# Edge sums of a graph attention layer: four weighted slots folded on VectorE before TensorE adds them, block records in bf16 pairs

## The chip, the cores and the metric

The kernel runs on one core of a Trainium2 chip. A core has TensorE (matrix products, results into PSUM), VectorE and ScalarE (elementwise work), GpSimd (here mostly the issuer of gathers) and SyncE (issuer of plain DMAs); they run side by side and meet at semaphores. The time is the device time of one launch in microseconds, median of three runs: 3198.76 us (3197.98 to 3199.24).

## The reference

One block of a graph transformer on 3125 nodes of width 256: a graph attention layer with its own feed-forward network, a polynomial self-attention ("mix"), and a mixture of eight experts. What the change touches is the sum over edges of the first. Cut to it:

```python
q = (feat @ Wq).reshape(N, H, D)            # N=3125 nodes, H=4 heads, D=64
k, v = (feat @ Wk).reshape(N, H, D), (feat @ Wv).reshape(N, H, D)
e = einsum('ehd,ehd->eh', k[src], q[dst]) / sqrt(H * D)   # 103125 edges, sorted by dst
ex = exp(e - segment_max(e, dst)[dst])
a = ex / segment_sum(ex, dst)[dst]
ft2 = segment_sum(v[src] * a[..., None], dst)
```

The mixer needs, for every head, sums of products of all pairs of 32 key features with the values, and then the same pairs of query features against those sums. It is independent of the edges, so the kernel runs both in one loop.

## The kernel before

**Stages.** A first stage normalises x and writes a table of keys and values (`kv_tab`), one of queries (`q_tab`), and a table of block records (`t3`). The second, `stage_edges_and_mix`, is the main loop and holds half of the time. `stage_merge` joins the partial sums by node; a feed-forward network and the experts follow.

**Edge tiles.** The sorted edges are cut into blocks of L = 8. A row of a tile is one block seen by one node: a node whose edges lie in several blocks has several rows, and a block that holds edges of several nodes stands in several rows. 126 tiles (`TILES`) of 128 rows hold them all; a row has eight slots, one for each edge of its block. Slots whose edge belongs to another node get a score of -1e30.

**Where a row finds its block** (`load_blocks`, `compare`, `find`, `settle`). SyncE loads 128 records of `t3`. VectorE's `compare(n)` makes a 128 x 128 matrix of zeros and ones (`later`: does the row stand at or behind the end of that block?). TensorE's `find(n)` multiplies it with the differences between consecutive records (three float32 products), which gives each row its eight sources and targets, its block number and its place among the nodes. VectorE's `settle(n)` turns this into indices. This runs ahead of the tile that uses it by AHEAD = 4 tiles.

**A tile's main work.** GpSimd gathers eight rows of `kv_tab` for each row of the tile, by eight indirect DMAs into a ring of four buffers (`ring`). `q_of_rows` copies the queries of the rows into PSUM by a product. VectorE multiplies keys and queries (`times_q`, two halves of four slots), adds up by head (`add_up`), masks (`keep_own`), takes the maximum (`top`) and subtracts it (`less_top`). ScalarE takes exponentials (`exps`), which stand behind each slot's values as a 65th column per head. Six of the eight slots are weighted on VectorE (`weigh(n, half)`, three slots each), slots 3 and 7 on ScalarE (`weigh_last`). TensorE adds the eight slots in PSUM by products with the identity (`sum_rows(n, half)`, 4 products of 128 x 260 in float32 each; a float32 product leaves two rows in the trace, so that a half is "x8"). I call those eight rows a burst. ScalarE copies the sum out (`keep_part`) and stores it.

**The mixer in between.** Each tile holds four steps c = 0 to 3, each with one mixer step (k = 0 to 8 of a tile of 125 nodes; eight heads and one step for the rest). In a step TensorE makes pair features (`bank_f`, line 1046 in the key half, line 1110 in the query half of the loop), ScalarE squares them (`phi`), and TensorE multiplies the squares (`bank_g`, line 1057 or 1118). I call a step with nothing else on TensorE a bare step. `mix_first` issues `bank_f`, `mix_last` issues `bank_g`; what the loop puts between them runs while ScalarE squares. Keys take tiles 0 to 58, queries the rest up to tile 118; the last seven tiles have no mixer work. In the key half line 1024 also projects the next nodes (`late`, 512 and 256 columns, once in nine steps).

**The order** is written out by hand, once for each engine. Each engine goes through its own queue in order and waits at semaphores. TensorE in iteration n: step 1 holds `q_of_rows(n+1)`, step 2 `sum_rows(n-1, 0)`, step 3 `sum_rows(n-1, 1)` and `find(n+5)`. VectorE: `times_q(n)` in step 0, `add_up(n)` in 1, `keep_own(n)`, `weigh(n-1)`, `top(n)`, `less_top(n)` in 2, `compare(n+5)` and `settle(n+4)` in 3. ScalarE: `keep_part(n-2)` in step 0, `exps(n)` and `weigh_last(n)` (eight instructions) in 3.

## Time and profile before

The profiled execution took 3198.07 us, of which 3196.2 us are the span from the first to the last instruction.

| | busy us | share | instructions |
|---|---|---|---|
| TensorE matmul | 2590.1 | 81% | 12877 |
| VectorE | 1714.0 | 54% | 4126 |
| ScalarE | 927.8 | 29% | 2801 |
| GpSimd | 1230.5 | 38% | 1283 |
| mean granted TensorE clock | 0.809 | | |
| `sum_ps<-val,ident` (line 1014), 2016 rows | 636.0 | | |

TensorE's clock has two levels in this trace, 1.00 (2.4 GHz) and 0.50 (1.2 GHz); a stretch with a mean of 0.82 had the full clock for 2 x 0.82 - 1 = 64% of it. A busy TensorE is not one at its peak: at the half clock the same rows take up to twice as long, and count as busy all that time. Idle time of an engine is put down to what ended it. Rows of busy time by stretch have, in this order, the stretch, its length, the busy us (and instructions) of TensorE's products, its weight loads, VectorE, ScalarE and GpSimd, then the granted clock, the share of the DMA engines and GB/s.

### The profile page before, as it was taken

The numbers are of one execution on the slowest core, as the hardware profiler recorded it, in microseconds if no ns is written. First come the engines' busy times: TensorE is split into PE (matmuls) and PEld (weight loads), VectorE is DVE, ScalarE is ACT, GpSimd is POOL, SyncE is SP. The second block draws the span as 40 slices with busy tenths as digits, with TensorE's granted clock in tenths as the row PEclk, the third lists the DMA queues.
The fourth block names the chain that finished last, engine by engine and source line by source line (L and its number), as shares of the span: only waits on it lengthen the run. The fifth ranks groups of instructions, "written<-read, shape, count | busy, mean of one in ns | idle before, by whom it ended". The sixth has DMA issues, their size and how long they took to land. (4 is left out here: it accounts for less than half of the span.)

```text
span 3196.2 us, 44614 instructions
## 1 busy us (share of the span) xinstructions
PE 2590.1 (81%) x12877; PEld 2038.5 (64%) x12877; DVE 1714.0 (54%) x4126; ACT 927.8 (29%) x2801; POOL 1230.5 (38%) x1283
## 2 busy tenths in 40 slices
PE   1367988989888999999999998667759940999996
PEld 0135767667676777777777777422238830888885
DVE  1436667666666666566565665744449971112111
ACT  0012434333343334334333343200025520222221
POOL 0006545555454555555455455533310016122221
PEclk8687888888888778778787787755569965999998
DMA  2236645555555656555555555622231023666664
GB/s 80 71 127 206 179 147 166 158 167 165 157 165 150 179 170 174 162 163 173 161 170 162 163 173 166 182 55 67 66 136 56 0 74 102 193 196 192 188 202 122
DMA packets 257056, 462.24 MB, mean 145 GB/s; under 512 B 51063, under 2 KB 176267, under 8 KB 256533
## 3 DMA queue, kind: packets, MB, share of 16 engines
q0 software_dynamic: 96256, 279.21, 31.0%
q1 hardware_dynamic: 139303, 160.68, 16.0%
q10 hardware_dynamic: 21294, 19.98, 1.8%
q8 instruction: 87, 1.43, 0.2%
q14 instruction: 116, 0.95, 0.1%
HBM read 401.48 MB, written 61.41 MB: 145 GB/s over the span
## 5 line engine op out<-in xcount | busy, mean ns | idle before, releaser
L662 POOL DMA_INDIRECT ring<-kv_tab,idx x1008 | 967.2, 960 | 1029.5 <-issue 714.6
L1014 PE MATMUL sum_ps<-val,ident 128*128 128x260 f32 x2016 | 636.0, 472 | 56.0 <-DVE val L760 55.2
L1014 PEld LDWEIGHTS sum_ps<-val,ident 128*128 128x128 f32 x2016 | 466.9, 240 | 167.1 <-DVE val L760 74.2
L731 DVE TENSOR_TENSOR prod<-ring,q_ps 128x1024 f32<-128x1024 f32 x252 | 302.0, 1211 | 13.5 <-DMA ring<-kv_tab,idx 13.5
L738 DVE TENSOR_REDUCE score<-prod 128x16 f32<-128x1024 f32 x252 | 300.9, 1208 | 0.0
L1118 PEld LDWEIGHTS bank_g<-g_acc,phi 124*125 124x125 f32 x1600 | 223.3, 213 | 72.1 <-ACT phi L968 67.7
L1057 PEld LDWEIGHTS bank_g<-v,phi 125*124 125x124 f32 x1600 | 216.3, 208 | 80.7 <-ACT phi L965 74.3
L1118 PE MATMUL bank_g<-g_acc,phi 124*125 124x33 f32 x1600 | 229.1, 291 | 40.0 <-ACT phi L968 40.0
L1057 PE MATMUL bank_g<-v,phi 125*124 125x33 f32 x1600 | 223.3, 287 | 46.6 <-ACT phi L965 25.0
L931 ACT ACTIVATE val<-ring,val 128x64 f32<-128x64 f32 x1008 | 253.7, 335 | 2.5
L965 ACT ACTIVATE phi<-bank_f 125x496 f32<-125x496 f32 x200 | 116.7, 584 | 450.7 <-PE bank_f L1046 450.2
L1867 POOL DMA_INDIRECT x_sum<-e_yw,to x64 | 99.7, 1558 | 379.3 <-DVE e_yw L1902 205.8
L1228 PE MATMUL step_ps<-scaled,hot 128*125 128x260 f32 x300 | 184.1, 717 | 71.4 <-DVE hot L1304 67.2
L760 DVE TENSOR_TENSOR val<-ring,val 128x768 f32<-128x768 f32 x252 | 238.8, 948 | 0.5 <-ACT val L922 0.3
L968 ACT ACTIVATE phi<-bank_f 124x500 f32<-124x500 f32 x200 | 117.3, 587 | 400.6 <-PE bank_f L1110 400.6
L1946 PE MATMUL e_h<-e_xT,e_w 128*128 128x256 f32 x1024 | 228.6, 382 | 0.0
L1962 PE MATMUL e_yps<-e_w,e_hT 128*128 128x256 f32 x1024 | 226.3, 379 | 0.9 <-issue 0.9
L1962 PEld LDWEIGHTS e_yps<-e_w,e_hT 128*128 128x128 f32 x1024 | 194.5, 190 | 27.7 <-issue 1.3
L1946 PEld LDWEIGHTS e_h<-e_xT,e_w 128*128 128x128 f32 x1024 | 193.7, 192 | 25.7 <-issue 0.3
L1919 ACT ACTIVATE e_hT<-e_h,small 128x256 f32<-128x256 f32 x256 | 107.5, 471 | 341.4 <-PE e_h L1946 341.4
L1898 DVE TENSOR_TENSOR e_y<-e_yps,e_b 128x512 f32<-128x512 f32 x32 | 22.1, 692 | 337.9 <-PE e_yps L1962 337.9
L1228 PEld LDWEIGHTS step_ps<-scaled,hot 128*125 128x125 f32 x300 | 74.1, 308 | 181.0 <-DVE hot L1304 177.0
(309 smaller groups left out, 3547.2 us busy)
## 6 DMA issues: line engine op xcount, KB each, us to landing
e_w<-L_ffn_W SPq DMA_DIRECT2D x64, 1024.0 KB, 5.5
parts<-part ACTq DMA_DIRECT2D x126, 130.0 KB, 3.8
loaded<-parts SPq DMA_DIRECT2D x126, 130.0 KB, 2.1
ring<-kv_tab,idx POOLq DMA_INDIRECT x1008, 3.9
q_win<-q_tab SPq DMA_DIRECT2D x126, 128.0 KB, 4.0
x_rows<-g_ring SPq DMA_DIRECT2D x16, 516.0 KB
xr<-x_rows SPq DMA_DIRECT2D x32, 258.0 KB, 5.5
kv_tab<-kv_t SPq DMA_DIRECT2D x25, 250.0 KB
```

Of the source, the lines that this page charges most:

```text
L662: pool.indirect_dma_start(out=ring[:, n % RING, e, :], out_offset=None, in_=t.kv_tab, in_offset=bass.IndirectOffsetOnAxis(ap=idx[n % 6][:, ...
L731: dve.tensor_tensor(prod[half][:, :, :], ring[:, n % RING, at, 0:F], bcast(q_ps[:, 0:F].unsqueeze(1), 128, L // 2, F), ALU.mult).then_inc( ...
L738: dve.tensor_reduce(score[:, at, :], prod[half][:, :, :].rearrange("p s (h d) -> p s h d", h=HG), AX.X, ALU.add).then_inc(reduced, 1)
L760: dve.tensor_tensor(val[n % 2][:, at, :, 0:DG], ring[:, n % RING, at, F:2 * F].rearrange("p s (h d) -> p s h d", h=HG), bcast(val[n % 2][: ...
L931: one = act.activation(val[n % 2][:, e, h, 0:DG], ring[:, n % RING, e, F + h * DG:F + (h + 1) * DG], ACT.Copy, scale=val[n % 2][:, e, h, D ...
L968: act.activation(phi_q, qf_ps, ACT.Square).then_inc(qphi_ready, 1)
L1014: mm = pe.matmul(rows_ps, t.ident[:, :], val[n % 2][:, e, :, :].rearrange("p h d -> p (h d)"), start=(e == 0), stop=(e == L - 1))
L1057: mm = pe.matmul(g_ps[:, b, :], phi_k[:, b * PB:(b + 1) * PB], v1[u % 2][:, k, :], start=True, stop=True)
L1118: mm = pe.matmul(y_ps[:, k, :], phi_q[:, b, :], x.g_acc[:, k, b, :], start=False, stop=(b == NPB - 1), skip_group_check=True)
L1228: pe.matmul(step_ps[n % 2][:, 0:FD], hot[n % 2][:, :], scaled[n % 2][:, :], start=True, stop=True).then_inc(step_ready, 1)
L1946: mm = pe.matmul(h_ps[:, b, :], w1[par][:, k, b * 128:(b + 1) * 128], xT[par][:, k, :], start=(k == 0), stop=(k == FC - 1))
L1962: mm = pe.matmul(y_ps[:, half, 0:F], hT[par][:, b, half * 128:(half + 1) * 128], w2[par][:, b, :], start=(b == 0), stop=(b == HB - 1))
```

## The change

Slots 0 to 3 are now weighted by one VectorE instruction, slots 4 to 7 by 16 ScalarE instructions instead of 8, four in each step. A new VectorE instruction, `fold`, adds slots 4 to 7 onto slots 0 to 3, and TensorE adds only four slots, one tile later than before. Block records are stored in bf16, each whole number as a multiple of 64 and a rest (both exact in bf16), `later` is bf16, and the row that stands for the first record comes from a second table by a DMA of its own; `find` is three bf16 products. The one-time work that builds the records grows.

```diff
@@ -364,25 +370,36 @@  (first projection stage, VectorE)
-                if u == 0:
-                    dve.wait_ge(edge_in, 12 * 16)
-                    dve.wait_ge(small_in, 6 * 16)
-                    for k in range(2):
-                        order(dve.tensor_copy(t3[:, :, k * L:(k + 1) * L], split(edges[k][0])))
-                elif u in (1, 2):
-                    k = u - 1
-                    order(dve.tensor_tensor(t3[:, :, PREV + k * L:PREV + (k + 1) * L], split(edges[k][1]), split(edges[k][0]), ALU.subtract))
+                if u < 2:
+                    k = u
+                    if k == 0:
+                        dve.wait_ge(edge_in, 12 * 16)
+                        dve.wait_ge(small_in, 6 * 16)
+                    for i in range(2):
+                        order(dve.tensor_scalar(high[i][:, :], edges[k][i][:, :], LOW, LOW, ALU.logical_shift_right, ALU.logical_shift_left))
+                        order(dve.tensor_tensor(low[i][:, :], edges[k][i][:, :], high[i][:, :], ALU.subtract))
+                    for c, part in ((k * L, high), (T3C + k * L, low)):
+                        order(dve.tensor_copy(stand[:, :, c:c + L], split(part[0])))
+                        order(dve.tensor_tensor(step_to[:, :, c:c + L], split(part[1]), split(part[0]), ALU.subtract))
...
@@ -668,7 +686,8 @@
-                sp.dma_start(blocks[n % 3][:, :], t.t3[ds(first, 128), :]).then_inc(blocks_in[n % 3], 16)
+                sp.dma_start(blocks[n % 3][1:128, :], t.t3[ds(first, 127), :]).then_inc(blocks_in[n % 3], 16)
+                sp.dma_start(blocks[n % 3][0:1, :], t.t3[ds(first + T3R, 1), :]).then_inc(blocks_in[n % 3], 16)
@@ -754,11 +773,18 @@
-            def weigh(n, half):
-                at = slice(half * L // 2, (half + 1) * L // 2 - 1)
+            def weigh(n):
                 dve.wait_ge(exp_ready, n + 1)
-                dve.tensor_tensor(val[n % 2][:, at, :, 0:DG], ring[:, n % RING, at, F:2 * F].rearrange("p s (h d) -> p s h d", h=HG),
-                                  bcast(val[n % 2][:, at, :, DG:DG + 1], 128, L // 2 - 1, HG, DG), ALU.mult).then_inc(val_ready, 1)
+                dve.tensor_tensor(val[n % 2][:, 0:L // 2, :, 0:DG],
+                                  ring[:, n % RING, 0:L // 2, F:2 * F].rearrange("p s (h d) -> p s h d", h=HG),
+                                  bcast(val[n % 2][:, 0:L // 2, :, DG:DG + 1], 128, L // 2, HG, DG), ALU.mult).then_inc(val_ready, 1)
+
+            def fold(n):
+                dve.wait_ge(val_ready, n + 1)
+                dve.wait_ge(act_val_ready, n + 1)
+                dve.tensor_tensor(val[n % 2][:, 0:L // 2, :, :].rearrange("p s h d -> p (s h d)"),
+                                  val[n % 2][:, 0:L // 2, :, :].rearrange("p s h d -> p (s h d)"),
+                                  val[n % 2][:, L // 2:, :, :].rearrange("p s h d -> p (s h d)"), ALU.add).then_inc(folded, 1)
@@ -895,16 +924,16 @@  (VectorE's loop, step 2 and 3)
                 if old:
-                    weigh(n - 1, 0)
+                    weigh(n - 1)
...
-                if old:
-                    weigh(n - 1, 1)
...
                 mix(n, 3, 0)
+                if old:
+                    fold(n - 1)
                 if n + AHEAD + 1 < TILES:
                     compare(n + AHEAD + 1)
@@ -978,13 +1006,15 @@  (ScalarE's loop)
                     mix_first(n, c)
-                    if c == 0 and n > 1:
+                    if c == 2 and n > 1:
                         keep_part(n - 2)
                     if c == 3 and n < TILES:
                         exps(n)
                     mix_last(n, c)
                     if c == 3 and n < TILES:
-                        weigh_last(n)
+                        weigh_slot(n, L // 2)
+                    elif c < 3 and 0 < n <= TILES:
+                        weigh_slot(n - 1, L // 2 + 1 + c)
@@ -995,9 +1025,9 @@
-                pe.matmul(where_ps, t.ones[0:1, :], blocks[n % 3][0:1, 0:2 * L + 1], start=True, stop=False)
-                pe.matmul(where_ps, later[n % 2][:, :], blocks[n % 3][:, PREV:PREV + 2 * L + 1], start=False, stop=True)
-                pe.matmul(local_ps, t.ones[:, :], later[n % 2][:, :], start=True, stop=True).then_inc(found, 1)
+                pe.matmul(where_ps, later[n % 2][:, :], blocks[n % 3][:, 0:T3C], start=True, stop=False)
+                pe.matmul(where_ps, later[n % 2][:, :], blocks[n % 3][:, T3C:2 * T3C], start=False, stop=True)
+                pe.matmul(local_ps, beside[:, :], later[n % 2][:, :], start=True, stop=True).then_inc(found, 1)
@@ -1149,18 +1176,19 @@  (TensorE's loop)
-            for n in range(TILES + 1):
+            for n in range(TILES + 2):
                 for c in range(4):
                     mix_first(n, c)
                     if c == 1 and n + 1 < TILES:
                         q_of_rows(n + 1)
-                    if c >= 2 and n > 0:
-                        sum_rows(n - 1, c - 2)
+                    if c == 0 and n > 1:
+                        sum_rows(n - 2)
                     if c == 3 and n + AHEAD + 1 < TILES:
                         find(n + AHEAD + 1)
                     mix_last(n, c)
```

`weigh_slot(n, e)` is `weigh_last` for one slot e: four ScalarE instructions, of which the last one of slot 7 raises `act_val_ready`.

On TensorE, in the query half, steps 2 and 3 of a tile and the start of the next stand like this before (`x4` is four products in a row; `bank_f` line 1110, `bank_g` line 1118):

```order
L1110 MATMUL bank_f<-u_T0,pair3 124x125 x4
L1014 MATMUL sum_ps<-val1,ident 128x260 x4
L1118 MATMUL bank_g<-g_acc,phi 125x33 x4
L1110 MATMUL bank_f<-u_T0,pair3 124x125 x4
L1014 MATMUL sum_ps<-val1,ident 128x260 x4
L998 MATMUL find_ps<-blocks2,ones 128x17
L999 MATMUL find_ps<-blocks2,later1 128x17
L1000 MATMUL find_ps<-later1,ones 128x128
L1118 MATMUL bank_g<-g_acc,phi 125x33 x4
L1110 MATMUL bank_f<-u_T0,pair3 124x125 x4
L1118 MATMUL bank_g<-g_acc,phi 125x33 x4
```

and like this in the changed kernel (`bank_f` is line 1137 there, `bank_g` line 1145):

```order
L1137 MATMUL bank_f<-u_T0,pair3 124x125 x4
L1145 MATMUL bank_g<-g_acc,phi 125x33 x4
L1137 MATMUL bank_f<-u_T0,pair3 124x125 x4
L1028 MATMUL find_ps<-blocks2,later0 128x17
L1029 MATMUL find_ps<-blocks2,later0 128x17
L1030 MATMUL find_ps<-later0,beside 128x128
L1145 MATMUL bank_g<-g_acc,phi 125x33 x4
L1137 MATMUL bank_f<-u_T0,pair3 124x125 x4
L1042 MATMUL sum_ps<-val0,ident 128x260 x4
L1145 MATMUL bank_g<-g_acc,phi 125x33 x4
```

Two bursts in steps 2 and 3 became one in step 0 of the next iteration; step 2 is bare, and step 3 holds only the find, whose first product waits for the compare.

On VectorE, steps 2 and 3 of one tile before:

```order
L744 SCALAR_TENSOR_TENSOR own<-foreign2,score 128x32 [waits e_less,e_reduced]
L760 TENSOR_TENSOR val1<-ring,val1 128x12x64 [waits e_exp]
L749 TENSOR_REDUCE m_all<-own 128x4 [waits e_scored]
L852 RECIPROCAL y_inv1<-bank_g 125x8 [waits q_sum]
L760 TENSOR_TENSOR val1<-ring,val1 128x12x64 [waits e_exp]
L754 TENSOR_TENSOR less0<-own,m_all 128x32 [waits e_exp,e_top]
L855 TENSOR_TENSOR xn_buf<-bank_g,y_inv1 125x256 [waits q_inv]
L499 TENSOR_TENSOR u_sq1<-x_buf 125x256 [waits late_read]
L711 TENSOR_SCALAR later1<-iota,blocks1 128x128 [waits e_found,blocks_in1]
```

and changed, with the fold (line 785) ahead of the compare (line 730):

```order
L763 SCALAR_TENSOR_TENSOR own<-foreign2,score 128x32 [waits e_less,e_reduced]
L778 TENSOR_TENSOR val1<-ring,val1 128x16x64 [waits e_exp]
L768 TENSOR_REDUCE m_all<-own 128x4 [waits e_scored]
L878 RECIPROCAL y_inv1<-bank_g 125x8 [waits q_sum]
L773 TENSOR_TENSOR less0<-own,m_all 128x32 [waits e_exp,e_top]
L881 TENSOR_TENSOR xn_buf<-bank_g,y_inv1 125x256 [waits q_inv]
L516 TENSOR_TENSOR u_sq1<-x_buf 125x256 [waits late_read]
L785 TENSOR_TENSOR val1<-val1 128x1040 [waits e_act_val,e_val]
L730 TENSOR_SCALAR later1<-iota,blocks1 128x128 [waits e_found,blocks_in1]
```

The fold waits for ScalarE's slot 7 (`e_act_val`), and the compare now stands behind that wait. On ScalarE, from step 3 of a tile to step 0 of the next before (line 922 is `exps`, line 931 a slot's instructions, line 968 `phi`, line 938 `keep_part`):

```order
L922 ACTIVATE val0<-less0 128x32 [waits e_sum,e_less]
L931 ACTIVATE val0<-ring,val0 128x64 [waits landed4,landed5,e_exp]
L931 ACTIVATE val0<-ring,val0 128x64 x7
L968 ACTIVATE phi<-bank_f 124x500 [waits q_f]
L938 ACTIVATE part1<-sum_ps 128x260 [waits part_out1,e_sum]
```

and from step 2 of a tile in the changed kernel (line 996 is `phi`, line 958 a slot, lines 966 and 968 `keep_part`, line 545 mixer work, line 951 `exps`):

```order
L996 ACTIVATE phi<-bank_f 124x500 [waits q_f]
L966 ACTIVATE part1<-sum_ps 128x260 [waits part_out1,e_sum]
L968 DMA parts<-part1 128x260 [waits e_part]
L545 ACTIVATE u_parts1<-u_unit1 125x8x32 [waits mq_scaled]
L958 ACTIVATE val0<-ring,val0 128x64 [waits landed5,e_exp]
L958 ACTIVATE val0<-ring,val0 128x64 x3
L996 ACTIVATE phi<-bank_f 124x500 [waits q_f]
L951 ACTIVATE val1<-less1 128x32 [waits e_sum,e_less]
```

Eight slot instructions after the exponentials became four in each step, and slot 7 stands in step 2, behind `keep_part`.

## Rows read from the trace of the kernel before

**Rows 1.** Busy time by engine in the main loop and in its tail

```profile
268.40:1991.80 1723.40, 1564.86 (x8483) 1265.85 (x8482) 1109.17 (x2453) 654.49 (x1952) 910.60 (x952) 0.82 0.57 167
1991.80:2072.00 80.20, 54.03 (x183) 40.78 (x183) 56.44 (x100) 22.99 (x82) 40.85 (x41) 0.80 0.58 174
```

**Rows 2.** Line 744, once a tile, within the main loop: durations, first and last start

```profile
L744 DVE SCALAR_TENSOR_TENSOR own<-foreign,score x119: 171/191/216, 268.4 to 1991.8; 128x32 f32<-128x32 f32 x119
```

**Rows 3.** Busy time by engine in four stretches between changes of TensorE's clock

```profile
1503.63:1510.46 6.83, 6.83 (x31) 5.92 (x31) 3.89 (x8) 1.74 (x4) 4.89 (x5) 0.50 0.75 230
1510.46:1520.70 10.24, 9.17 (x67) 7.49 (x66) 6.33 (x13) 5.29 (x17) 6.16 (x7) 1.00 0.76 215
1520.70:1527.53 6.83, 6.83 (x23) 5.73 (x24) 5.32 (x15) 0.75 (x2) 2.84 (x3) 0.50 0.26 72
1527.53:1534.35 6.82, 6.14 (x48) 5.39 (x46) 4.24 (x6) 3.78 (x13) 4.78 (x5) 1.00 0.76 232
```

**Rows 4.** Timeline of TensorE, two tiles later in the loop (start, us, rows, idle before)

```profile
1502.17 0.42 PE L1110 MATMUL bank_f<-u_T,pair 96*124 96x125 bf16 x4
1503.27 1.58 PE L1118 MATMUL bank_g<-g_acc,phi 124*125 124x33 f32 x8 [0.68 <-ACT phi L968]
...
1508.16 3.11 PE L1014 MATMUL sum_ps<-val,ident 128*128 128x260 f32 x8
...
1524.45 3.49 PE L1014 MATMUL sum_ps<-val,ident 128*128 128x260 f32 x8
...
1528.58 0.42 PE L1110 MATMUL bank_f<-u_T,pair 96*124 96x125 bf16 x4
...
1530.74 0.39 PE L998 MATMUL find_ps<-blocks,ones 1*128 1x17 f32 x2
...
1531.61 0.96 PE L1118 MATMUL bank_g<-g_acc,phi 124*125 124x33 f32 x8
```

**Rows 5.** Busy time: bare step, full and half clock; a burst at half clock

```profile
1022.41:1024.37 1.96, 1.29 (x11) 0.99 (x11) 1.76 (x3) 1.09 (x4) 1.57 (x2) 1.00 0.88 214
1504.66:1507.70 3.04, 3.04 (x15) 2.61 (x16) 3.00 (x6) 0.59 (x1) 2.43 (x3) 0.50 0.90 298
1013.98:1017.76 3.78, 3.78 (x12) 2.90 (x11) 3.78 (x13) 1.00 (x1) 1.63 (x2) 0.50 0.36 99
```

**Rows 6.** Timeline of TensorE: the two projections of a mixer row tile

```profile
1007.29 1.11 PE L1024 MATMUL bank_l<-xn_buf,x_buf 128*125 128x256 f32 x4
...
1027.90 3.75 PE L1024 MATMUL bank_l<-xn_buf,x_buf 128*125 128x512 f32 x4
```

**Rows 7.** Timeline of ScalarE

```profile
1502.63 0.59 ACT L968 ACTIVATE phi<-bank_f 124x500 f32<-124x500 f32 x1 [1.03 <-PE bank_f L1110]
1503.11 0.38 ACT L938 ACTIVATE part<-sum_ps 128x260 f32<-128x260 f32 x1
...
1503.90 0.42 ACT L537 ACTIVATE u_parts<-u_rest 125x256 bf16<-125x256 f32 x1 [0.40 <-ACT part L938]
...
1516.06 2.01 ACT L931 ACTIVATE val<-ring,val 128x64 f32<-128x64 f32 x8
```

**Rows 8.** VectorE's groups, first half of the loop (busy us, mean ns, idle before)

```profile
L731 DVE TENSOR_TENSOR prod<-ring,q_ps 128x1024 f32<-128x1024 f32 x119 | 144.1, 1211 | 1.6 <-DMA ring<-kv_tab,idx 1.6
...
L760 DVE TENSOR_TENSOR val<-ring,val 128x768 f32<-128x768 f32 x118 | 111.9, 949 | 0.0
...
L711 DVE TENSOR_SCALAR later<-iota,blocks 128x128 f32<-128x128 f32 x60 | 16.6, 277 | 0.0
```

**Rows 9.** Timeline of VectorE: one compare

```profile
1524.62 0.45 DVE L711 TENSOR_SCALAR later<-iota,blocks 128x128 f32<-128x128 f32 x1
```

**Rows 10.** Timeline of VectorE in the first projection stage

```profile
113.92 0.99 DVE L371 CAST t_rows<-src_at 128x808 f32<-128x808 int32 x1 [61.02 <-DMA win_id<-c_win_id]
...
118.76 0.41 DVE L353 TENSOR_SCALAR xn_t<-x_buf,mean,rstd 125x256 f32<-125x256 f32 x1 [0.85 <-DVE t_rows L374]
...
124.91 0.41 DVE L353 TENSOR_SCALAR xn_t<-x_buf,mean,rstd 125x256 f32<-125x256 f32 x1 [2.72 <-issue]
```

More of the change, by code:

```diff
@@ L58 @@
 N_STEPS = TILES + NT - 1
-T3W = 36
-PREV = 17
-LAST = 34
+T3C = 2 * L + 1
+T3W = 2 * T3C + 2
+T3R = 128 * NBP + 128
+LOW = 6
 AHEAD = 4
@@ L273, in stage_project @@
         edges = [[s.sb(f"{n}{k}", [128, NBP * L], I32) for k in range(2)] for n in ("src_at", "dst_at")]
-        t3 = s.sb("t3_rows", [128, NBP, T3W])
+        step_to, stand = s.sb("step_to", [128, NBP, T3W], BF16), s.sb("stand", [128, NBP, T3W], BF16)
+        high, low = ([s.sb(f"{n}{k}", [128, NBP * L], I32) for k in range(2)] for n in ("high", "low"))
         blk = s.sb("blk", [128, NBP])
-        tail = s.sb("t3_tail", [128, T3W])
+        blk_i = s.sb("blk_i", [128, 2, NBP], I32)
+        past_at = s.sb("past_at", [128, NBP])
+        tail = s.sb("t3_tail", [128, T3W], BF16)
         zero = s.sb("zero", [128, F])
@@ L580, in stage_edges_and_mix @@
         ring = t.ring
-        blocks = [s.sb(f"blocks{i}", [128, T3W]) for i in range(3)]
+        blocks = [s.sb(f"blocks{i}", [128, T3W], BF16) for i in range(3)]
         q_win = [s.sb(f"q_win{i}", [128, F]) for i in range(3)]
-        later = [s.sb(f"later{i}", [128, 128]) for i in range(2)]
+        later = [s.sb(f"later{i}", [128, 128], BF16) for i in range(2)]
+        beside = s.sb("beside", [128, 128], BF16)
         spread = [s.sb(f"spread{i}", [128, 128]) for i in range(6)]
@@ L637, in stage_edges_and_mix @@
             s.sem("e_" + n) for n in ("compared", "found", "idx", "spread", "find_read", "placed"))
-        q_ready, q_read, reduced, scored, top_ready, less_ready, exp_ready, val_ready, act_val_ready, sum_ready, part_ready, carrier = (
-            s.sem("e_" + n) for n in ("q", "q_read", "reduced", "scored", "top", "less", "exp", "val", "act_val", "sum", "part", "carrier"))
+        q_ready, q_read, reduced, scored, top_ready, less_ready, exp_ready, val_ready, act_val_ready, folded, folding, sum_ready, part_ready, carrier = (
+            s.sem("e_" + n) for n in ("q", "q_read", "reduced", "scored", "top", "less", "exp", "val", "act_val", "folded", "folding", "sum", "part", "carrier"))
         c_in, x_in, added, iotas = s.sem("mixc_in"), s.sems("q_x_in", 2), s.sem("added"), s.sem("iotas")
@@ L1006, in q_of_rows, with sum_rows @@
                 pe.matmul(q_ps[:, 0:F], spread[n % 6][:, :], q_win[n % 3][:, :], start=True, stop=True).then_inc(q_ready, 1)
-            def sum_rows(n, half):
-                pe.wait_ge(val_ready, 2 * n + half + 1)
-                pe.wait_ge(act_val_ready, n + 1)
-                if half == 0:
-                    wait(pe, part_ready, n)
-                for e in range(half * L // 2, (half + 1) * L // 2):
+            def sum_rows(n):
+                pe.wait_ge(folded, n + 1)
+                wait(pe, part_ready, n)
+                for e in range(L // 2):
                     mm = pe.matmul(rows_ps, t.ident[:, :], val[n % 2][:, e, :, :].rearrange("p h d -> p (h d)"),
-                                   start=(e == 0), stop=(e == L - 1))
-                if half:
-                    mm.then_inc(sum_ready, 1)
+                                   start=(e == 0), stop=(e == L // 2 - 1))
+                mm.then_inc(sum_ready, 1)
             def late(u, kind):
```

57 lines of the change are left out of this document (35 added, 22 removed).

## The prediction

> **What bounds the kernel now.** I read the busy times by stretch first. From 268.4 to 1991.8 us TensorE is busy 1564.86 of 1723.40 us, 91%; VectorE 64%, ScalarE 38%, GpSimd 53% [rows 1]. Line 744 runs once a tile, 119 times from the first start to the last, so 118 tiles took 1723.4 us, 14.60 us each [rows 2]. GpSimd's 952 gathers need 910.6 us [rows 1]; with the 0.3 us that separate them they would allow about 10 us a tile. The loop is TensorE's, and what TensorE can do depends on its clock: the mean is 0.82, which is the full level for 64% of the time.
>
> Then the clock in time [rows 3] beside TensorE's timeline [rows 4]. The clock fell at 1503.63, rose at 1510.46, fell at 1520.70, rose at 1527.53, fell at 1534.35. Ahead of each rise TensorE was in a burst, which had begun at 1508.16 and 1524.45: the rise comes 2.3 and 3.1 us into it. Each fall comes in the bare steps behind the second burst and the find. The last ended with the burst at 1530.74, 3.6 us before the fall. In the half stretches TensorE counts as busy throughout (6.83 of 6.83 us), but with 31 and 23 rows, while the full ones hold 67 and 48: busy is not fast.
>
> A bare step takes 1.96 us at the full clock and 3.04 at the half [rows 5]: at full, 1.10 us pass from `bank_f` to `bank_g` (1502.17 to 1503.27) [rows 4], in which ScalarE squares. What stands between them is therefore partly hidden. From 1528.58 to 1531.61 burst and find together put 3.03 us there: 1.93 us more than bare, of which the find is 0.87 (1530.74 to 1531.61) and the burst 1.06 [rows 4]. At the half clock a burst lasts 3.78 us [rows 5], behind a `bank_f` of about 0.46, in place of a gap of 1.42: 2.8 us more.
>
> **What goes and what comes, per tile.** I price a tile at either clock. Steps: 4 x 1.96 = 7.84 full, 4 x 3.04 = 12.16 half. The projections of the key half stand openly behind `bank_g`: 256 columns 1.11 us full, 512 columns 3.75 us half [rows 6]; halved and doubled for the other clock, 3.0 and 5.9 us each 2.25 tiles, 1.34 and 2.6 a tile; the query half has wide products of its own there, taken at the same price. Before: 7.84 + 2 x 1.06 + 0.87 + 1.34 = 12.17 full; 12.16 + 2 x 2.8 + 1.7 + 2.6 = 22.06 half. With 64% of the time at full this makes 1 / (0.64/12.17 + 0.36/22.06) = 14.51 us against the measured 14.60, so the prices hold.
>
> Removed: one burst (1.06 or 2.8), and the find's open 0.87 or 1.7. Three bf16 products in its place I take at 0.3 to 0.5 us, between nothing and the float32 price; in a bare step they would be hidden.
>
> Added on VectorE: the weighting is 768 elements twice at 0.95 us now, and becomes one of 1024, which takes 1.21 in the product of the same shape; the fold of 1040 elements about 1.23 [rows 8]. Net +0.54 us a tile, 9.4 (1109.17 / 118) to 9.9 us, under the tile time. Added on ScalarE: eight instructions more, 2.0 us [rows 7], 5.5 to 7.6 us. Neither binds by its sum.
>
> **The new wait.** The fold waits for slot 7, which ScalarE weights in step 2 behind that step's `phi` and `keep_part`. Behind the fold on VectorE stands the compare; for that TensorE's find of step 3 waits, and behind the find `bank_g` of step 3. Before, VectorE could run ahead: the compare ran at 1524.62 [rows 9], 6.1 us before its find at 1530.74. Now nothing of it may start before `bank_f` of step 2. From that `bank_f` (1502.17): `phi` +0.46 to +0.94, the part and its store until +1.73 (1503.90), slot 7 +2.75 (half of the 2.01 us of eight), fold +4.0, compare +4.3 [rows 4, 7, 8]. Then the find 0.35 and a hand-over 0.1: `bank_g` of step 3 at +4.75, where a bare one stood at 1.96 + 1.10 = 3.06. So 1.7 us more per tile at the full clock. At the half clock `bank_g` was due at 3.04 + 1.42 = 4.46 and comes at about 5.25: 0.8 more. Bounds: nothing, if ScalarE and VectorE lead more than I see; 2.7, if the mixer's pieces on ScalarE in that step (0.42, [rows 7], and more with the transposed copy) stand ahead of slot 7.
>
> After: 7.84 + 1.06 + 1.7 + 1.34 = 11.94 full; 12.16 + 2.8 + 0.8 + 2.6 = 18.36 half. At equal clock both beat before; all hangs on the share of the full clock.
>
> **The share.** Before, two bursts with a find stood close together; the clock rose in the first and the second ran at full. Now one burst stands in step 0, then come three steps without any and, in the third of them, the new wait. By the rows, the clock rises about 2.7 us into a burst that finds it at half, and falls some 3.6 us (after 1530.74) to 6 us (1514.5 to 1520.70, with other wide products in between) behind the last burst. A half-clock burst whose end is hastened by the rise is over after 3.3 us, so the full clock lasts 4.2 to 6.6 us of a tile of about 15.5: 27 to 43%; the projections add a little in the key half, a rise missed now and then takes some away. I take 34%. Then 1 / (0.34/11.94 + 0.66/18.36) = 15.52 us, 1.01 more than the same sum gave before: 118 x 1.01 = +119 us.
>
> **The rest.** The records cost VectorE more in the first stage: 8 instructions of 808 elements in each of the first two turns against 2 and 1, at 0.99 us plus the hand-over, 1.03 [rows 10]: +13.4; smaller ones +2. VectorE waited in that stretch about 6.3 us in four gaps, two of them shown (0.85, 2.72) [rows 10]; they can swallow part: +9 to +15, I take +11. The stage's later waits are for its own stores, turn by turn, and give nothing back. The tail (80 us, [rows 1]) loses 0.5 us of VectorE a tile, hidden under the gathers, and the last tile's fold 1.2 us against half a sum saved: nothing, within 3 us. Two DMAs for a block load are off the path, loaded tiles ahead. Merge, network and experts are not touched.
>
> Sum: 3198.07 us of the profiled execution + 119 + 11 = 3328 us; that execution lies 0.7 us under the median shown, too little to matter.
>
> **Rivals.** *The clock holds* (faster). If 64% stays, a tile takes 1 / (0.64/11.94 + 0.36/18.36) = 13.66 us, 0.85 less: -100 + 11, 3109 us. For it: the removed burst makes each tile shorter, so that bursts do not move apart as much as their number falls. Against it: rows 3, where falls come within a few us of bursts ending. The Trainium skill (TensorE: Matmul & The Clock Gate, HAM oscillation — how this bites in real kernels) has it that the clock is lost by long waits between bursts of products; the change leaves no long ones, so by that rule the full clock should stay. The trace differs: the clock fell at 1503.63 with a wait of 0.68 us before it [rows 4].
> *The new wait does not bind.* Without it 10.24 and 17.56 us; at 34%, 14.13, 0.38 less: -45 + 11, 3164 us (faster). For it: the compare's lead of 6.1 us; against: the order on VectorE gives that lead away.
> *Half clock nearly throughout* (slower still). A lone burst need not raise the clock each time; at a share of 15%, 1 / (0.15/11.94 + 0.85/18.36) = 16.99 us, 2.48 more: +293 + 11, 3502 us. It decides once bursts are more than some 15 us apart, since a slower tile parts them further.
> *VectorE becomes the bound.* 9.9 us busy plus the wait for `bank_g` between compare and the mixer's add (1.3 us) is 11.2, under 11.94: only at full clock, and then close.
>
> **Chances.** My forecast 0.48, with a range of its own of 3230 to 3420; half clock nearly throughout 0.17; clock holds 0.13; wait does not bind 0.12; cases in between, small losses 0.05, no change 0.05. A measurement tells 0.2%, 6 us, from no change. Slower 0.70, same 0.05, faster 0.25. The range 3130 to 3440 leaves out most of the first rival and the upper part of the third.
>
> **What would show it.** In the changed profile: rows of `sum_ps` halved to 1008; a granted clock in the loop near 0.67 instead of 0.82; idle time of TensorE at `find_ps` ended by `later`, near 1 us a tile; idle time of VectorE before the fold ended by ScalarE's `val`; a tile of 15.5 us between starts of the `own` instruction; the first stage 11 us longer. I am wrong if the clock stays above 0.78, or if the find waits for nothing.

## The result and the profile after

The changed kernel takes 3284.4 us (median of 8 runs, 3279.8 to 3295.4) against 3198.4 us before on the same chip (3196.5 to 3199.4): a ratio of 1.0273, with an interval of 1.026 to 1.0286, or 86 us more. Forecast were 3328 us in a range of 3130 to 3440. The profiled execution of the changed kernel took 3295.6 us (before: 3198.1), so its trace has 97.5 us to account for. Its page:

```profile
span 3293.7 us, 43634 instructions
...
PE 2404.9 (73%) x11491; PEld 1894.3 (58%) x11491; DVE 1799.4 (55%) x4150; ACT 1167.8 (35%) x3809; POOL 1290.0 (39%) x1284
...
PEclk8686677776777667676776767655559985999998
...
L958 ACT ACTIVATE val<-ring,val 128x64 f32<-128x64 f32 x2016 | 529.5, 336 | 38.3 <-ACT part L966 35.9
L1042 PE MATMUL sum_ps<-val,ident 128*128 128x260 f32 x1008 | 420.6, 590 | 26.8 <-DVE val L785 26.8
L785 DVE TENSOR_TENSOR val<-val 128x1040 f32<-128x1040 f32 x126 | 156.4, 1241 | 266.0 <-ACT val L958 266.0
L1028 PE MATMUL find_ps<-blocks,later 128*128 128x17 bf16 x126 | 21.9, 174 | 312.4 <-DVE foreign L742 298.0
```

The products of the sum were halved as written, and each of those left got longer: 590 ns, where the mean before was 472. TensorE stands idle for 312.4 us ahead of the find, ended mostly by `foreign`; VectorE stands idle for 266.0 us ahead of the fold, ended by ScalarE's `val`.

The rows that answer to [rows 1] and [rows 2]: the `own` instruction (line 763 now), then busy time in the loop, and in two stretches inside it.

```profile
L763 DVE SCALAR_TENSOR_TENSOR own<-foreign,score x119: 176/191/193, 277.7 to 2078.9; 128x32 f32<-128x32 f32 x119
```

```profile
277.70:2078.90 1801.20, 1397.16 (x7195) 1138.60 (x7193) 1183.37 (x2452) 878.03 (x2892) 959.71 (x945) 0.70 0.54 158
1495.53:1519.42 23.89, 19.28 (x88) 16.84 (x87) 15.27 (x28) 11.12 (x37) 13.53 (x14) 0.50 0.50 145
1519.42:1526.25 6.83, 4.96 (x39) 3.85 (x37) 3.85 (x10) 3.47 (x10) 2.79 (x3) 1.00 0.61 188
```

A tile takes 1801.20 / 118 = 15.26 us where it took 14.60. TensorE is busy 78% of that, no longer 91%, and the mean clock is 0.70 instead of 0.82: full for 41% of the time (0.407 before rounding), not 64%. One whole stretch of 23.9 us, longer than a tile and a half, passes at the half clock; before, the half stretches of [rows 3] were 6.8 us.

Of the 97.5 us, the loop has 77.8 (1801.2 against 1723.4), the work up to the first `own` 9.3 (277.7 against 268.4), and all behind the loop 10.4.

### The profile page after: what moved, and what is told of

Its sections match the earlier page's. It is cut to its first block and busy times, and to the rows that moved or that the text cites. A ratio compares the mean times of both kernels' runs of the same rounds, so it can differ in the third digit from the quotient of the medians.

```text
span 3293.7 us, 43634 instructions
## 1 busy us (share of the span) xinstructions
PE 2404.9 (73%) x11491; PEld 1894.3 (58%) x11491; DVE 1799.4 (55%) x4150; ACT 1167.8 (35%) x3809; POOL 1290.0 (39%) x1284
## 5 line engine op out<-in xcount | busy, mean ns | idle before, releaser
L680 POOL DMA_INDIRECT ring<-kv_tab,idx x1008 | 1026.8, 1019 | 1061.5 <-ACT val L958 560.4
L958 ACT ACTIVATE val<-ring,val 128x64 f32<-128x64 f32 x2016 | 529.5, 336 | 38.3 <-ACT part L966 35.9
L1042 PE MATMUL sum_ps<-val,ident 128*128 128x260 f32 x1008 | 420.6, 590 | 26.8 <-DVE val L785 26.8
L1042 PEld LDWEIGHTS sum_ps<-val,ident 128*128 128x128 f32 x1008 | 306.6, 313 | 104.0 <-DVE val L785 30.5
L1145 PEld LDWEIGHTS bank_g<-g_acc,phi 124*125 124x125 f32 x1600 | 269.4, 252 | 75.1 <-ACT phi L996 69.4
L1145 PE MATMUL bank_g<-g_acc,phi 124*125 124x33 f32 x1600 | 278.1, 327 | 42.0 <-ACT phi L996 42.0
L1084 PEld LDWEIGHTS bank_g<-v,phi 125*124 125x124 f32 x1600 | 254.4, 240 | 89.6 <-ACT phi L993 64.1
L1084 PE MATMUL bank_g<-v,phi 125*124 125x33 f32 x1600 | 263.5, 317 | 53.9 <-DVE slv_acc L829 21.8
L785 DVE TENSOR_TENSOR val<-val 128x1040 f32<-128x1040 f32 x126 | 156.4, 1241 | 266.0 <-ACT val L958 266.0
L1028 PE MATMUL find_ps<-blocks,later 128*128 128x17 bf16 x126 | 21.9, 174 | 312.4 <-DVE foreign L742 298.0
L996 ACT ACTIVATE phi<-bank_f 124x500 f32<-124x500 f32 x200 | 117.1, 585 | 325.3 <-PE bank_f L1137 320.2
```

What stands on the lines that cost most here:

```text
L680: pool.indirect_dma_start(out=ring[:, n % RING, e, :], out_offset=None, in_=t.kv_tab, in_offset=bass.IndirectOffsetOnAxis(ap=idx[n % 6][:, ...
L785: dve.tensor_tensor(val[n % 2][:, 0:L // 2, :, :].rearrange("p s h d -> p (s h d)"), val[n % 2][:, 0:L // 2, :, :].rearrange("p s h d -> p ...
L958: one = act.activation(val[n % 2][:, e, h, 0:DG], ring[:, n % RING, e, F + h * DG:F + (h + 1) * DG], ACT.Copy, scale=val[n % 2][:, e, h, D ...
L996: act.activation(phi_q, qf_ps, ACT.Square).then_inc(qphi_ready, 1)
L1042: mm = pe.matmul(rows_ps, t.ident[:, :], val[n % 2][:, e, :, :].rearrange("p h d -> p (h d)"), start=(e == 0), stop=(e == L // 2 - 1))
L1084: mm = pe.matmul(g_ps[:, b, :], phi_k[:, b * PB:(b + 1) * PB], v1[u % 2][:, k, :], start=True, stop=True)
```

## Experiments

Times are medians; a ratio is to the kernel before on the same chip, with its 95% interval. "Share" is the part of the loop at the full clock, which is (mean clock - 0.5) / 0.5, taken before the mean is rounded. In short, with the tile time in the loop and TensorE's wait ahead of the find there:

| kernel | us | tile, us | share | find waits, us |
|---|---|---|---|---|
| before | 3198.4 | 14.60 | 0.64 | none |
| changed | 3284.4 | 15.26 | 0.41 | 271.6 |
| e1 settle and compare ahead of the fold | 3121.6 | 13.79 | 0.48 | 25.2 |
| e2 bf16 records alone | 3098.6 | 13.68 | 0.64 | 1.5 |
| e3 fold alone | 3462.8 | 16.78 | 0.33 | 265.4 |
| e4 slots earlier on ScalarE | 3105.9 | 13.72 | 0.49 | 117.1 |
| e5 = e1 + e4 | 3055.6 | 13.27 | 0.50 | 23.0 |
| e6 = e5 + 4 idle products a tile | 2932.8 | 12.20 | 0.71 | 7.8 |
| e7 = e5, one product of the sum a step | 3190.8 | 14.43 | 0.33 | 5.3 |
| e8 = e2, two products of the sum a step | 3152.4 | 14.14 | 0.65 | 17.9 |
| e9 = e5, products 0, 1, 2, 1 in the steps | 3117.1 | 13.69 | 0.39 | 8.0 |
| e10 = changed + 4 idle products a tile | 3160.0 | 14.11 | 0.57 | 151.7 |
| e11 = e2 + 3 idle products a tile | 2980.3 | 12.67 | 0.83 | 2.9 |
| e12 = e5 + 6 idle products a tile | 2862.2 | 11.56 | 0.84 | 7.0 |

### The two halves of the change: e2 and e3

e2 is the kernel before with the changed records, the bf16 `later` and the bf16 find; weighting and sum stay as they were. e3 is the reverse: records, compare and find of before in float32, and the changed weighting, fold and sum.

```diff
 e2, TensorE (of the kernel before)
-                pe.matmul(where_ps, t.ones[0:1, :], blocks[n % 3][0:1, 0:2 * L + 1], start=True, stop=False)
-                pe.matmul(where_ps, later[n % 2][:, :], blocks[n % 3][:, PREV:PREV + 2 * L + 1], start=False, stop=True)
+                pe.matmul(where_ps, later[n % 2][:, :], blocks[n % 3][:, 0:T3C], start=True, stop=False)
+                pe.matmul(where_ps, later[n % 2][:, :], blocks[n % 3][:, T3C:2 * T3C], start=False, stop=True)
...
```

> The bf16 half alone: records, compare matrix and find as in the changed kernel, the weighting and the eight products of the sum as before. Theory: the find's open 0.87 us (1.7 at the half clock) becomes about 0.2 to 0.4, some 0.6 us a tile or 70 us, against 9 us more in the first stage: about 3140 us (3110 to 3175). Rival (the clock gives it back: fewer wide products, more half clock): 3195 to 3215 us, with the granted clock in the loop under 0.80.

> The fold half alone: weighting, fold, sum of four and their places as in the changed kernel, records and find in float32 as before. Theory (the loss comes from the fold's place and the clock, the bf16 part helps a little): first stage 9 us shorter than in the changed kernel, the find 0.5 to 1 us a tile longer behind the same wait: 3320 us (3285 to 3370). Rival (the bf16 part is to blame): at or under 3200 us.

Measured: e2 3098.6 us, ratio 0.9685 (0.9662 to 0.9709); e3 3462.8 us, ratio 1.083 (1.0812 to 1.0848). Their loops, e2 first:

```profile
279.20:1893.40 1614.20, 1446.51 (x8131) 1179.26 (x8129) 1108.31 (x2453) 652.57 (x1952) 919.30 (x946) 0.82 0.61 176
```

```profile
269.40:2248.90 1979.50, 1586.95 (x7546) 1310.55 (x7546) 1183.28 (x2454) 877.34 (x2891) 960.83 (x949) 0.66 0.49 145
```

So the change is a gain and a loss: the bf16 find is worth 100 us, and the fold with its order of work costs 3284.4 - 3098.6 = 186 us on top of it. The signs were as expected; both times lie outside the ranges that I had given, e2 below and e3 above, so that each half does more than I had put on it. e2 keeps the clock of before, 0.82, and takes 0.92 us off a tile. e3 costs 264 us alone. The wait ahead of the find is no longer than in the changed kernel (265.4 us against 271.6), but behind it now stand the slow float32 products, 360 ns for each of the first kind; the three kinds together are busy for 227 us of the loop, where the bf16 ones of the changed kernel are for 73, and the share is lower too.

```profile
L1006 PE MATMUL find_ps<-blocks,ones 1*128 1x17 f32 x236 | 66.6, 360 | 265.4 <-DVE foreign L723 265.4
```

### The chain of waits: e1, e4 and e5

e1 changes only VectorE's order in step 3, e4 only ScalarE's: slot 5 already in step 3, slot 6 in step 0, slot 7 in step 1. e5 does both.

```diff
 e1, VectorE, step 3
                 mix(n, 3, 0)
-                if old:
-                    fold(n - 1)
                 if n + AHEAD + 1 < TILES:
                     compare(n + AHEAD + 1)
-                mix(n, 3, 1)
                 if n + AHEAD < TILES:
                     settle(n + AHEAD)
+                if old:
+                    fold(n - 1)
+                mix(n, 3, 1)
```

```diff
 e4, ScalarE
                         weigh_slot(n, L // 2)
-                    elif c < 3 and 0 < n <= TILES:
-                        weigh_slot(n - 1, L // 2 + 1 + c)
+                        weigh_slot(n, L // 2 + 1)
+                    elif c < 2 and 0 < n <= TILES:
+                        weigh_slot(n - 1, L // 2 + 2 + c)
```

> The changed kernel with one move on VectorE: compare(n+5) and settle(n+4) stand ahead of fold(n-1) in step 3 instead of around it. TensorE's find no longer waits for ScalarE's slot 7. Theory (the new wait costs about 1.5 to 2.5 us a tile): the idle time of TensorE before the find (312 us in the changed kernel) falls under 60 us and the time falls to about 3100 us (3050 to 3170), faster than before. Rival (the loss is the clock alone; the wait only moves work that would wait anyway): the idle time appears elsewhere, in front of bank_g or the sums, the granted clock in the loop stays at 0.70 or falls, and the time stays at 3270 to 3300 us.

> The changed kernel with ScalarE's slots one step earlier: slots 4 and 5 in step 3, slot 6 in step 0, slot 7 in step 1 (was step 2). VectorE's order is unchanged, the fold still stands ahead of the compare, but its input is ready sooner. Theory: VectorE's 266 us of waiting for slot 7 go to under 60, and with them most of the find's wait: 3120 us (3070 to 3190). Rival (VectorE's own place behind the fold is what delays the find): TensorE still waits over 200 us before the find and the time stays above 3230 us.

> Both moves together: compare and settle ahead of the fold, and ScalarE's slots one step earlier. Theory: each move alone took away most of the wait (3121.6 and 3105.9 us), so the second adds little, what is left of TensorE's waits before the find and the sum goes: 3085 us (3065 to 3105). It then still does not beat the bf16 half alone (3098.6 us) clearly, although TensorE has eight rows less a tile, because the clock's full share in the loop stays at about half (0.48 to 0.52, against 0.64 in the bf16 half alone). Rival (no clock effect, the fold's saving was only masked by waits): a tile 1 us shorter than in the bf16 half alone, 2980 us, with a share of 0.6 or more.

Measured: e1 3121.6 us, ratio 0.976 (0.9743 to 0.9776); e4 3105.9, 0.9711 (0.9695 to 0.9727); e5 3055.6, 0.9552 (0.9536 to 0.9568). The loop of e1 and its find (62.7 us of waiting over the whole trace, just above the 60 that I had expected):

```profile
275.70:1902.70 1627.00, 1361.03 (x7193) 1101.18 (x7192) 1183.70 (x2454) 876.45 (x2893) 972.19 (x945) 0.74 0.60 175
```

```profile
L1028 PE MATMUL find_ps<-blocks,later 128*128 128x17 bf16 x118 | 22.8, 193 | 25.2 <-DVE foreign L742 25.1
```

The same for e4, where the fold's wait (second row) is nearly gone while the find still waits 117 us for `foreign`:

```profile
L1029 PE MATMUL find_ps<-blocks,later 128*128 128x17 bf16 x118 | 21.2, 180 | 117.1 <-DVE foreign L742 117.1
...
L785 DVE TENSOR_TENSOR val<-val 128x1040 f32<-128x1040 f32 x117 | 144.5, 1235 | 27.4 <-ACT val L958 27.4
```

and the loop of e5:

```profile
277.30:1842.60 1565.30, 1332.30 (x7195) 1072.24 (x7193) 1178.88 (x2454) 872.50 (x2896) 978.12 (x944) 0.75 0.62 181
```

Neither order takes any work away, and either ends the loss: 163 us by e1, 179 by e4, 229 by both. The chain is therefore shown as a cause. But e1 and e4 stay 23 and 7 us slower than e2, which still has the eight wide products, and e5 is just 43 us better. Between the loops of e2 and e5 lie 49 us, and they add up from three parts: the products of the sum are busy 220 us less, TensorE is idle 65 us more (233 against 168), and everything else on TensorE is busy 106 us longer, at a share of 0.50 where e2 has 0.64. So the four products taken out save far less than their own time, in part because other products then take longer and in part because TensorE waits more.

### Spreading the products of the sum: e7, e8 and e9

If the clock falls for want of wide products in three steps of four, four products might do more when each stands in a step of its own. e7 is e5 with one product of the sum in each step, e8 is e2 with two in each step, both with `keep_part(n - 3)` in step 0. e9 is e5 with none, one, two and one product in steps 0 to 3.

```diff
 e7
-                    if c == 2 and n > 1:
-                        keep_part(n - 2)
+                    if c == 0 and n > 2:
+                        keep_part(n - 3)
...
-            def sum_rows(n):
+            def sum_rows(n, e):
...
-                    if c == 0 and n > 1:
-                        sum_rows(n - 2)
+                    if n > 1:
+                        sum_rows(n - 2, c)
```

```diff
 e8
-                for e in range(half * L // 2, (half + 1) * L // 2):
+                for e in (2 * c, 2 * c + 1):
```

```diff
 e9
-                for e in range(L // 2):
+                for e in ((), (0,), (1, 2), (3,))[c]:
```

> The kernel with both moves, the four products of the sum spread over the four steps, one (two rows) in each, with keep_part in step 0 of the iteration after. Theory: at the full clock a product of 0.48 us fits in the 0.83 us in which TensorE waits for the squares; a tile at full becomes 9.2 us by TensorE and then VectorE's 10 to 11 us bind; no step is without a wide product, so that the clock stays: full share 0.75 or more, about 2850 us (2780 to 2950). Rival (only a dense burst raises the clock; spread products never do): share under 0.3, a tile of 14 to 15 us, 3120 to 3230 us.

> The bf16 half alone, without the fold, its eight products spread over the four steps, two (four rows) in each, one iteration later, with keep_part in step 0 of the iteration after. Theory: two products of 0.96 us stick out of the 0.83 us gap by little, against 1.06 us open for each burst of four: a tile at full of about 11 us, full share 0.8 or more, about 2850 us (2790 to 2960), near the spread fold, since VectorE has 0.54 us less to do. Rival (only dense bursts raise the clock): share under 0.4, 3150 us or more.

> The spread sum again, without the wait that the first version of it had brought in (TensorE's product of step 0 waited 146 us for keep_part of the same step): no product in step 0, one in step 1, two in step 2, one in step 3, keep_part in step 0. Theory (that wait and the slowness it brought spoiled it; wide products count wherever they stand): the wait goes, the full share is 0.45 or more, a tile 12.9 to 13.4 us, 3050 us (2990 to 3090). Rival (spread products do not raise the clock, only a dense burst does): share under 0.35 and 3130 us or more.

Measured: e7 3190.8 us, ratio 0.9987 (0.9965 to 1.0008); e8 3152.4, 0.985 (0.9834 to 0.9867); e9 3117.1, 0.9748 (0.968 to 0.9817). All three are slower than I expected. In e7 and e8 I had built a wait of my own: the first product, in step 0, waits until `keep_part` of the same step has emptied the accumulator. The row of e7, then that of e8:

```profile
L1043 PE MATMUL sum_ps<-val,ident 128*128 128x260 f32 x933 | 433.0, 559 | 153.6 <-ACT part L966 153.6
```

```profile
L1036 PE MATMUL sum_ps<-val,ident 128*128 128x260 f32 x1865 | 612.3, 459 | 181.9 <-ACT part L960 181.9
```

So their times say little on spreading. Their shares do say something: e7 has 0.33, but e8, with two wide products in every step and no burst, has 0.65, as much as e2 with its bursts. Spread products can hold the clock, against the rival of e8 (a share under 0.4). The loop of e8:

```profile
276.20:1944.50 1668.30, 1436.02 (x8123) 1187.43 (x8122) 1114.73 (x2452) 654.46 (x1951) 913.79 (x947) 0.83 0.58 171
```

e9 has no such wait and is still 62 us slower than e5 (its four runs spread from 3095 to 3136 us). Its loop in two halves, and 40 us of its second half:

```profile
278.00:1090.00 812.00, 699.76 (x3455) 533.97 (x3454) 643.75 (x1402) 446.33 (x1481) 509.93 (x494) 0.75 0.62 181
1090.00:1893.20 803.20, 717.42 (x3739) 613.38 (x3738) 534.86 (x1053) 431.93 (x1415) 477.11 (x452) 0.64 0.59 171
```

```profile
1560.00:1600.00 40.00, 36.80 (x164) 32.21 (x164) 21.06 (x43) 19.57 (x65) 17.39 (x17) 0.50 0.50 148
```

In the first half the clock is as in e5 (0.75), in the second 0.64, where e5 keeps 0.75. There four wide products spread over a tile hold it less well than the same four in one burst, with TensorE busy 89% of the time by its row (717.42 of 803.20). Why it is the second half alone that loses, and whether the later place of `keep_part` has a part in it, these runs don't settle.

### The clock by itself: e6, e12, e10 and e11

These put work in. Products of the identity matrix with itself go into columns 260 to 387 of the bank of `sum_ps`, which nothing reads, so the output is the reference's whole computation. In e6, e10 and e12 `keep_part` moves one step earlier so that the bank is free.

```diff
 e6, TensorE's loop, ahead of the find (on e5); e12 the same with range(3) and one iteration fewer
+                    if c >= 2 and 1 < n <= TILES:
+                        wait(pe, part_ready, n - 1)
+                        for _ in range(2):
+                            pe.matmul(sum_ps[:, 260:388], t.ident[:, :], t.ident[:, :], start=True, stop=True)
...
-                    if c == 2 and n > 1:
+                    if c == 1 and n > 1:
                         keep_part(n - 2)
```

e10 adds the products of e6 to the changed kernel; fold, slots and compare stay where they are, but `keep_part` moves with it, and that takes it out from between `phi` and slot 7 in step 2. e11 adds three such products in step 1 to e2 and moves nothing.

> The kernel with both moves, keep_part in step 1 instead of 2, and in steps 2 and 3 of each tile two more products of the identity with itself (128 x 128, float32), which nothing reads: eight more rows a tile, issued while ScalarE squares. They compute nothing of the output. Theory (the loss is the clock that falls in steps without wide products): the full share rises to 0.6 or more, and the time falls below that of the kernel with both moves by 30 us or more, to about 3040 us. Rival (TensorE is simply bound by its work, the clock follows from that): more work, 3100 us or more, 10 us or more above both moves.

> The kernel of 2932.8 us with three useless products in steps 2 and 3 instead of two. Theory: three last 0.7 us at the full clock and still fit in the gap of 0.83 us, 1.4 us at the half clock against 0.95; share 0.75 or more, 2915 us (2890 to 2940). Rival (what is lost by products that stick out exceeds the gain): 2945 us or more.

> The changed kernel with its fold, slots and compare where they are, and the useless products of before (two of the identity with itself in steps 2 and 3, with keep_part in step 1). They compute nothing of the output. Theory (wait and clock are two losses): the wait before the find stays at 200 us or more, the full share rises from 0.41 to 0.55 or more, and the time falls from 3284 to about 3190 us (3140 to 3240). Rival (the clock is low only because TensorE waits): the share stays under 0.47 and the time at 3270 us or more.

> The bf16 half alone (3098.6 us) with three useless products of 128 x 128 in step 1 of each tile, in the half of the tile that has no burst; they compute nothing of the output. Theory: share from 0.64 to 0.72 or more, a tile 0.4 us shorter, 3050 us (3010 to 3085), still above the fold with idle products (2932.8), since TensorE has one burst more. Rival (the share is already as high as it gets): 3098 us or more.

Measured: e6 2932.8 us, ratio 0.9161 (0.9137 to 0.9186); e12 2862.2, 0.8939 (0.891 to 0.8968); e10 3160.0, 0.9866 (0.9833 to 0.9899); e11 2980.3, 0.928 (0.9223 to 0.9337). All four ended lower than the time I had named, e6, e11 and e12 by far. e6, its loop and one stretch inside it, then its products:

```profile
278.10:1717.40 1439.30, 1286.38 (x8131) 1073.73 (x8129) 1173.45 (x2453) 871.00 (x2896) 986.08 (x943) 0.86 0.67 197
1530.48:1578.26 47.78, 43.10 (x342) 36.90 (x342) 40.43 (x86) 33.07 (x109) 33.72 (x30) 1.00 0.66 190
```

```profile
L1043 PE MATMUL sum_ps<-val,ident 128*128 128x260 f32 x936 | 291.6, 466 | 0.8 <-DVE val L785 0.8
...
L1196 PE MATMUL sum_ps<-ident 128*128 128x128 f32 x936 | 170.8, 311 | 0.0
```

and a part of its timeline, TensorE in two steps of a tile:

```profile
1533.96 0.42 PE L1138 MATMUL bank_f<-u_T,pair 96*124 96x125 bf16 x4
1534.22 0.66 PE L1196 MATMUL sum_ps<-ident 128*128 128x128 f32 x4
1535.34 1.06 PE L1146 MATMUL bank_g<-g_acc,phi 124*125 124x33 f32 x8 [0.46 <-ACT phi L996]
```

The loops of e12, e10 and e11, in this order:

```profile
276.70:1641.10 1364.40, 1242.90 (x8598) 1059.75 (x8596) 1170.27 (x2454) 869.16 (x2896) 990.61 (x941) 0.92 0.72 208
```

```profile
277.20:1941.60 1664.40, 1416.54 (x8131) 1173.77 (x8129) 1183.46 (x2454) 876.86 (x2896) 971.63 (x944) 0.78 0.59 171
```

```profile
278.30:1773.20 1494.90, 1366.67 (x8833) 1168.51 (x8831) 1108.45 (x2454) 652.90 (x1952) 926.43 (x947) 0.91 0.66 191
```

The added products stand where TensorE waits for `phi` anyway: in that row 0.66 us of them still leaves 0.46 us of waiting, so they cost no time there. The share goes from 0.50 to 0.71 (e6) and 0.84 (e12), and the time falls by 123 us and 71 more.

e11 is the cleanest of them, as nothing is moved: work is added, the find waits 2.9 us where it waited 1.5, the share goes from 0.64 to 0.83, and the time falls by 118 us. In the loop the added products are busy for 122 us; TensorE's other products are busy for 202 us less, and its idle time shrinks by 39. That shows the clock as a loss of its own. What it doesn't show is whether the width of the added products counts or only that they fill short gaps: no run has narrow idle products.

With e10 the time falls by 124 us against the changed kernel, but that is no second proof. I had expected its find to wait 200 us or more; in the loop it waits 151.7 (192.5 over the whole trace), 120 less than in the changed kernel:

```profile
L1028 PE MATMUL find_ps<-blocks,later 128*128 128x17 bf16 x118 | 20.5, 174 | 151.7 <-DVE foreign L742 151.7
```

How much of that is the earlier `keep_part` and how much the clock (the share goes from 0.41 to 0.57) was not separated. e12 is the best version, 10.6% below before. How much further it goes, and what real work in place of the idle products would give, was not tried.

## Why the prediction was right in sign and 44 us too high

**The direction and its two reasons hold.** Forecast was slower, by a new wait and a smaller share of the full clock, in spite of less work. e5 removes the first reason and gains 229 us; that a low share costs time by itself is shown by e11 and e6, which raise it with added work and gain 118 and 123 us.

**The new wait: place right, size short.** I had the find wait for `later`, at +1.7 us a tile (full clock) or +0.8 (half), with TensorE idle for about 1 us. It waits 271.6 / 118 = 2.3 us, ended by `foreign`. TensorE after the change:

```profile
1508.57 0.66 PE L1137 MATMUL bank_f<-u_T,pair 96*124 96x125 bf16 x4
...
1511.61 0.66 PE L1137 MATMUL bank_f<-u_T,pair 96*124 96x125 bf16 x4
1514.52 0.17 PE L1028 MATMUL find_ps<-blocks,later 128*128 128x17 bf16 x1 [2.25 <-DVE foreign L742]
...
1514.64 1.83 PE L1145 MATMUL bank_g<-g_acc,phi 124*125 124x33 f32 x8
```

ScalarE and VectorE in the same stretch:

```profile
1509.27 0.59 ACT L996 ACTIVATE phi<-bank_f 124x500 f32<-124x500 f32 x1 [1.51 <-PE bank_f L1137]
1509.76 0.38 ACT L966 ACTIVATE part<-sum_ps 128x260 f32<-128x260 f32 x1
...
1510.54 0.42 ACT L554 ACTIVATE u_parts<-u_rest 125x256 bf16<-125x256 f32 x1 [0.40 <-ACT part L966]
1510.86 1.05 ACT L958 ACTIVATE val<-ring,val 128x64 f32<-128x64 f32 x4
```

```profile
1512.01 1.24 DVE L785 TENSOR_TENSOR val<-val 128x1040 f32<-128x1040 f32 x1 [6.41 <-ACT val L958]
1513.17 0.28 DVE L730 TENSOR_SCALAR later<-iota,blocks 128x128 bf16<-128x128 f32 x1
...
1514.16 0.22 DVE L742 TENSOR_SCALAR foreign<-find_ps,nneg 128x8 f32<-128x8 f32 x1
```

From `bank_f` of step 2 at 1508.57, slot 7 ends at +3.34, the fold at +4.68, the compare at +4.88, and there my chain ended. The find has a second condition, though (`find_read`): its bank must have been read by `settle` of the tile before, whose last instruction is `foreign`. It stands behind the compare on VectorE and ends at 1514.38, +5.81. So `bank_g` of step 3 starts at +6.07 and not at about +5.25; against the +4.46 of a bare half-clock step it is 1.6 us late, twice the 0.8 of the sum. The failed step is "Behind the fold on VectorE stands the compare; for that TensorE's find of step 3 waits": true, but not the last of its waits. e1 moves `settle` too, and the wait falls from 271.6 to 25.2 us.

**The share: mechanism right, size too low.** I took 34%, the trace shows 41%. With the right share, my own prices give 1 / (0.407/11.94 + 0.593/18.36) = 15.1 us a tile against 15.26 measured; the missing 0.2 us is of the size of the overlooked part of the wait. With 34% they gave 15.52. The two errors had opposite signs, a wait too short and a share too low, so that part of the closeness is luck. What is left is the loop: +78 us in place of +119. My estimate of how long the full clock lasts was taken from bursts at a distance of 16 us in one neighbourhood [rows 3, 4], and carried over to a single burst; the mean over the loop came out higher.

**The rest.** The find's removed time was right: 0.87 us (full) or 1.7 us (half) off a tile at 64% full would make 1.1 us, and e2 shows 0.92, less its new products. The first stage took +9.3 us for a forecast of +11, but by another sum. The compare against `past`, seven times, became faster, which I had not seen; before, then after:

```profile
L385 DVE TENSOR_TENSOR p_past<-t_rows,thr x7: 3390/3394/3400, 130.0 to 168.7; 128x1818 f32<-128x1818 f32 x7
```

```profile
L402 DVE TENSOR_TENSOR p_past<-past_at,thr x7: 2040/2042/2044, 139.8 to 170.3; 128x1818 f32<-128x1818 f32 x7
```

That is 7 x 1.35 = 9.5 us back. If all of it counted for the stage, the added work cost about 19, more than the 15.4 I counted before taking off what waits could swallow; no run shows the two apart. Behind the loop I had said nothing, within 3 us; it took 10.4 more. 4.8 of these lie in the last seven tiles (66.9 us against 62.1), where the mean clock was 0.68 against 0.80. The other 5.6 lie in stages that the change doesn't touch (1147.9 us behind the last `own` against 1142.3). In the traces of e1 to e6 the same part takes 1141.1 to 1143.8 us, so they are not the change's; the profiled execution took 11 us more than the median.

**The rivals.** *The clock holds* is out: 0.70. The rule that I put beside it covers only a part of what happens here. The Trainium skill (TensorE: Matmul & The Clock Gate, HAM oscillation — how this bites in real kernels) ties the loss of the clock to long waits for data between products. Here the clock lay at half for 23.9 us, in which TensorE was busy for 19.28 of them and waited at most 2.25 us at a time, and in e9 for 40 us with 36.80 busy. Nor does the busy share of TensorE in the loop order the kernels: e9 is busy 88% at a share of 0.39, e8 86% at 0.65. *The new wait does not bind* is out by e1 and e4. Its removal was 164 us in my sum, from 3328 to 3164, at an unchanged share; e1 gave 163, e4 179 and both 229, but the share rose with it, from 0.41 to 0.48, 0.49 and 0.50. *Half clock nearly throughout* didn't come, but e3 went that way (0.33). Bursts more than some 15 us apart, as I had put its onset, did not bring it: a tile takes 15.26 us in the changed kernel and 16.78 in e3, at shares of 0.41 and 0.33, far from 0.15. *VectorE* is busy 66% in the loop and waits; even in e12, at 11.56 us a tile and 9.9 busy, it isn't the bound alone.

## What to carry to other kernels

Where an instruction is put behind a new wait on an in-order engine, follow everything queued behind it, and list all conditions of the one who waits at the end: the last of them sets the time, and here that was a buffer's reader and not its writer. Before counting the removal of wide products as a gain, look at what the mean granted clock depends on; in this loop, whose TensorE mostly runs small products, four wide ones fewer a tile saved 43 us (e5 against e2), where their own time was 220. This loop was sped up by products that nobody reads, placed where TensorE waits anyway.
